# A gated attention and feed-forward kernel in split float32: ten small SBUF tensors declared behind the large ones

## The chip, the cores and the metric

The kernel runs on one core of a Trainium2 chip. The metric is device time in microseconds (us), as the median of three runs. Engines are named as in the profile: PE is TensorE's matmul stream, PEld its weight loads, DVE is VectorE, ACT ScalarE, POOL GpSimd, SP SyncE.

## The reference

32 batches of 128 tokens with 128 features go through one cross-attention block (16 heads of 64, causal) and one quantised feed-forward block, each behind a layer norm and a scalar gate:

```python
# xattn: q from the normed x; k, v from the context; Wq, Wk, Wv are 128 x 1024, Wo 1024 x 128
dots = einsum('bhid,bhjd->bhij', q @ Wq, k @ Wk) * 64 ** -0.5    # then mask, causal, softmax
out = einsum('bhij,bhjd->bhid', softmax(dots), v @ Wv) @ Wo + bo
x = x + tanh(g_xattn) * out
# ffn: both weights fake-quantised to 8 bits plus a rank-16 term; 128 -> 512 -> 128
x = x + tanh(g_ffn) * proj(gelu(fc(layernorm(x))))
```

## The kernel before

Everything stays in SBUF. Each tensor is a block of bytes at the same place in all 128 partitions, and the blocks are laid one behind the other in the order in which the program declares them, each rounded up to a multiple of 32 bytes. The first one, X, starts at byte 16,512.

The work is a software pipeline over slots, one slot for each batch (c in `slot(i, c)`). In a slot TensorE computes the scores of one batch (L822, reads `qk`), turns the probabilities of the batch before it (L837, `prob` against `ident`), projects the heads of the batch before that with `Wo_sb` (L867), and applies probabilities to `v` (L855). Between these stand six jobs that make q, k and v ahead of time. A job of kind "qk" is `project_qk` with six matmuls of 256 columns; one of kind "v" is `project_v` with three matmuls of 512 columns. So a slot has one run of 30 such matmuls in the order qk, qk, v, qk, qk, v: 24 of 256 columns and 6 of 512.

Full float32 accuracy is had from two float32r parts. The layer-normed input and the context (`tT_hi`, `tT_lo`) and the weights (`Wq_hi`, `Wq_lo` and so on) are each split into a high and a low part, and three matmuls are added up in one PSUM bank:

```python
def split3(dst, w_hi, w_lo, m_hi, m_lo):                        # L767
    pe.matmul(dst, w_hi, m_hi, start=True, stop=False)          # L768
    pe.matmul(dst, w_hi, m_lo, start=False, stop=False)         # L769
    return pe.matmul(dst, w_lo, m_hi, start=False, stop=True)   # L770
```

The second argument of `pe.matmul` is the stationary operand, which a weight load (LDWEIGHTS, engine PEld in the profile) brings in; the third is the moving operand, which is read while the matmul runs. In `project_qk` the weights are stationary and `tT` moves. In `project_v` it is the other way round: `tT` is stationary and 512 columns of `Wv` move. The feed-forward block's first layer (`ups`, which also goes through `split3`) has `W1_hi`/`W1_lo` stationary and 512 columns of `tT` moving. The output projection (L867) has `headT` stationary and `Wo_sb` moving; the feed-forward block's second layer (`downs`, L1028) has the hidden values, kept in `v`, stationary and `W2T` moving. In the profile's names the pair behind `<-` stands in alphabetical order, which tells nothing of which operand moves.

The first pair of batches is projected by other code, L918, with the same three matmuls for each bank. Slots run one behind the other: 14 at the start and in a loop of three passes, the rest written out. After the last slot the feed-forward block goes over eight groups of four batches.

The raw weights land by DMA in `prob` and `probT`, and are split from there; `Wo_sb`, `gbias`, `gates`, `Wf`, `bfc` and `factors` are themselves targets of DMAs.

Of the kernel before, what the change touches and what calls it, by code (L numbers as in the profile page):

```python
# [12 lines left out]
P = 128  # L13
# [3 lines left out]
CHUNKS = FF // P  # L17
# [39 lines left out]
def build(nc, x, ctx, mask, g_xattn, g_ffn, Wq, Wk, Wv, Wo, bo, W_fc, b_fc, W_proj, b_proj, lora, out):  # L57
    st = ExitStack()
    with st:
        def sb(name, shape, dt=F32):  # L60
            return st.enter_context(nc.sbuf_tensor(name, shape, dt))
# [18 lines left out]
        rowmin = sb("rowmin", [P, 2, HEADS])  # L80
        rowsum = sb("rowsum", [P, 2, HEADS])
        invsum = sb("invsum", [P, 2, HEADS])
        stats = sb("stats", [P, 4, 6])
        meanvar = sb("meanvar", [P, 4, 2])
        rstd = sb("rstd", [P, 4])
        power = sb("power", [P, 4])
        Wq_hi = sb("Wq_hi", [P, INNER], F32R)
        Wq_lo = sb("Wq_lo", [P, INNER], F32R)
        Wk_hi = sb("Wk_hi", [P, INNER], F32R)
# [1 line left out]
        Wv_hi = sb("Wv_hi", [P, INNER], F32R)  # L91
        Wv_lo = sb("Wv_lo", [P, INNER], F32R)
        Wo_sb = sb("Wo_sb", [P, FEATS, P])
        gates = sb("gates", [P, 2])
        gbias = sb("gbias", [P, 2, P])
        Wf = sb("Wf", [P, 2, FF])
        Wt = sb("Wt", [P, 2, FF])
        W1_hi = sb("W1_hi", [P, FF], F32R)
        W1_lo = sb("W1_lo", [P, FF], F32R)
        W2T = sb("W2T", [P, CHUNKS, P])  # L100
        bfc = sb("bfc", [P, CHUNKS])
        factors = sb("factors", [RANK, 2 * (P + FF)])
        Wl = sb("Wl", [P, 2, FF])
        wabs = sb("wabs", [P, 2])
        wmax = sb("wmax", [2, 1])
        wrow = sb("wrow", [2, P])
        wscale = sb("wscale", [P, 4])

        Afc, BfcT = factors[:, 0:P], factors[:, P:P + FF]
# [984 lines left out]
```

How the kernel before makes its waits and increments, by code:

```python
        @block.sync  # L170
# [17 lines left out]
            sp.dma_start(CT[:, 4 * P:], ctx[:, 4 * P:]).then_inc(ld_c2, 16)  # L188
            sp.dma_start(Wo_sb[:, :, :], Wo.rearrange("p (q d) -> p q d", d=P)).then_inc(ld_wo, 16)
            sp.dma_start(X[:, 6 * P:], x[:, 6 * P:]).then_inc(ld_x2, 16)
            sp.dma_start(maskb[:, 4 * P:], maskb_v[:, 4 * P:].to_broadcast([P, (BATCHES - 4) * P]))\
                .then_inc(ld_mask, 16)
            sp.dma_start(Wf[:, 0, :], W_fc).then_inc(ld_ffn, 16)
            sp.dma_start(Wf[:, 1, :], W_proj).then_inc(ld_ffn, 16)
            sp.dma_start(bfc[:, :], b_fc).then_inc(ld_bfc, 16)
            for c in range(GROUPS - 1):
                sp.wait_ge(f_out, c + 1)
                sp.dma_start(out[:, 4 * c * P:(4 * c + 4) * P], X[:, 4 * c * P:(4 * c + 4) * P])\
                    .then_inc(stored, 16)
            for n in range(2):
                b = BATCHES - 4 + 2 * n
                sp.wait_ge(f_out, GROUPS + n)
                sp.dma_start(out[:, b * P:(b + 2) * P], X[:, b * P:(b + 2) * P]).then_inc(stored, 16)
            sp.wait_ge(stored, 16 * (GROUPS + 1))
# [1 line left out]
        @block.gpsimd  # L208
# [2 lines left out]
            pool.memset(causal[:, :], 0.0).then_inc(consts_set, 1)  # L211
            pool.memset(power[:, :], -0.5).then_inc(consts_set, 1)
            pool.wait_ge(ident_set, 1)
            pool.affine_select(out=ident[:, :], in_=ident[:, :], compare_op=ALU.not_equal, fill=1.0,
# [69 lines left out]
            pair_rstd(0, 1)  # L284
            pool.wait_ge(ln_done, 2)
            pool.wait_ge(ld_c1, 16)
```

## Time and profile before

| what | value |
|---|---|
| median of 3 runs | 453.17 us (452.2 to 453.99) |
| the profiled execution's own time | 453.68 us |
| its span, first to last instruction | 451.9 us |
| granted TensorE clock, mean share of full | 0.996 |
| PE busy / PEld busy | 442.4 us (98%) / 409.1 us (91%) |
| DVE / ACT / POOL busy | 342.3 / 330.1 / 198.8 us |
| chain of work that ended last, PE's share | 93% |

Busy is the union of the times in which an engine has an instruction under way. Two matmuls overlap, so PE's busy time says that it is never empty, not how fast it goes. How fast it goes is read from the distance between two starts, called pitch here. A recorded matmul lasts longer than its pitch, by the time that it takes to get through the array.

### The profile page before, as it was taken

How to read it: one execution, taken by the hardware profiler on the slowest of the kernel's cores; microseconds unless marked ns; L12 is line 12 of the kernel's file. 1: busy time of each engine (PE TensorE's matmuls, PEld its weight loads, DVE VectorE, ACT ScalarE, POOL GpSimd, SP SyncE). 2: the span in 40 equal slices, each digit the busy share in tenths (PEclk: the TensorE clock that was granted, in tenths of full speed). 3: DMA queues.
4: the chain of work that ended last, by engine and by line, in shares of the span. 5: the costliest groups of instructions: out<-in, count | busy, mean ns of one | idle time of the engine just before them, and what ended most of it. 6: DMA issues, size and time to landing. Idle time of an engine off the chain costs nothing.

```text
span 451.9 us, 13485 instructions
## 1 busy us (share of the span) xinstructions
PE 442.4 (98%) x4472; PEld 409.1 (91%) x4472; DVE 342.3 (76%) x1681; ACT 330.1 (73%) x1280; POOL 198.8 (44%) x221
## 2 busy tenths in 40 slices
PE   6989999999999999999999999999999999999997
PEld 5879999999999999999999999999999998899897
DVE  3878878878787878788878787878879889745541
ACT  4698777777777778888877777877777778645531
POOL 2465454435453535353544444464545445413420
PEclk9899999999999999999999999999999999999999
DMA  6910000000000000000000000000000000001101
GB/s 212 396 65 2 1 4 1 1 0 0 0 0 0 0 0 1 2 1 2 2 2 1 3 1 2 2 1 2 1 3 2 2 2 2 1 0 48 43 30 71
DMA packets 4548, 10.31 MB, mean 23 GB/s; under 512 B 896, under 2 KB 1920, under 8 KB 4240
## 3 DMA queue, kind: packets, MB, share of 16 engines
q1 hardware_dynamic: 3744, 8.39, 4.9%
q10 hardware_dynamic: 752, 1.26, 0.8%
q8 instruction: 28, 0.46, 0.4%
q14 instruction: 24, 0.20, 0.1%
HBM read 7.56 MB, written 2.10 MB: 21 GB/s over the span
## 4 chain that ended last, share of the span: by engine, by line
PE 93%; DVE 2%; DMA 2%; issue 1%; POOL 1%; ACTq 0%; ACT 0%; POOLq 0%; DVEq 0%
PE A L822 13%; PE O L855 13%; PE T L837 13%; PE O L867 12%; PE A L768 11%; PE A L770 11%; PE A L769 11%; PE T L1028 6%; DMA prob<-in_L_xattn_Wq 2%; DVE prob L517 1%; POOL prob L236 1%; PE A L776 1%; PE O L997 1%; DVE v L492 1%; PE O L918 0%
## 5 line engine op out<-in xcount | busy, mean ns | idle before, releaser
L236 POOL TENSOR_TENSOR prob<-prob,invsum 128x512 f32<-128x512 f32 x128 | 134.7, 1056 | 191.6 <-DVE invsum L525 191.6
L366 ACT ACTIVATE prob<-prob,rowmin 128x128 f32<-128x128 f32 x512 | 198.4, 396 | 0.0
L517 DVE CUSTOM_DVE_ANT_0 prob<-A,bias 128x128 f32<-128x128 f32 x512 | 113.1, 286 | 17.8 <-PE A L822 17.2
L366 ACT ACTIVATION_READ_ACCUMULATOR prob<-prob,rowmin 128x1 f32 x512 | 100.2, 196 | 0.0
L375 ACT ACTIVATE probT<-T 128x512 f32<-128x512 f32 x64 | 37.7, 589 | 78.1 <-PE T L837 78.0
L837 PE MATMUL T<-ident,prob 128*128 128x128 f32 x512 | 68.8, 276 | 1.1 <-POOL prob L236 1.0
L822 PE MATMUL A<-qk 64*128 64x128 f32 x1024 | 66.0, 278 | 1.4 <-ACT qk L360 0.7
L822 PEld LDWEIGHTS A<-qk 64*128 64x128 f32 x1024 | 59.7, 188 | 7.0 <-issue 5.1
L360 ACT ACTIVATE qk<-A 128x512 f32<-128x512 f32 x120 | 64.3, 586 | 1.0 <-PE A L770 0.6
L855 PEld LDWEIGHTS O<-probT,v 128*64 128x64 f32 x1024 | 55.2, 137 | 9.6 <-issue 8.9
L855 PE MATMUL O<-probT,v 128*64 128x128 f32 x1024 | 63.2, 276 | 0.4 <-DVE tT_lo L712 0.4
L867 PE MATMUL O<-Wo_sb,headT 128*128 128x128 f32 x512 | 62.9, 275 | 0.0
L837 PEld LDWEIGHTS T<-ident,prob 128*128 128x128 f32 x512 | 56.4, 141 | 5.7 <-POOL prob L236 1.8
L492 DVE COPY v<-A 128x512 f32<-128x512 f32 x62 | 42.5, 686 | 24.9 <-PE A L770 23.9
L867 PEld LDWEIGHTS O<-Wo_sb,headT 128*128 128x128 f32 x512 | 60.0, 192 | 0.1
L538 DVE COPY headT<-O 128x512 f32<-128x512 f32 x64 | 43.8, 690 | 11.0 <-PE O L855 9.9
L531 DVE COPY probT<-T 128x512 f32<-128x512 f32 x64 | 43.6, 681 | 2.3 <-PE T L837 2.3
L517 DVE DVE_READ_ACCUMULATOR2_ANT rowmin<- 128x1 f32 x512 | 42.6, 83 | 0.0
L443 ACT ACTIVATE v<-A,bfc 128x512 f32<-128x512 f32 x32 | 21.7, 689 | 22.3 <-PE A L770 22.1
L768 PE MATMUL A<-tT_hi,Wq_hi 128*128 128x256 f32 x120 | 35.9, 300 | 0.0
L768 PE MATMUL A<-tT_hi,Wk_hi 128*128 128x256 f32 x120 | 33.4, 279 | 0.0
L769 PE MATMUL A<-tT_lo,Wq_hi 128*128 128x256 f32 x120 | 33.4, 278 | 0.0
(163 smaller groups left out, 735.9 us busy)
## 6 DMA issues: line engine op xcount, KB each, us to landing
CT<-in_ctx SPq DMA_DIRECT2D x1, 1792.0 KB, 11.5
out<-X SPq DMA_DIRECT2D x7, 256.0 KB, 2.0
X<-in_x SPq DMA_DIRECT2D x1, 1664.0 KB, 15.5
prob<-in_L_xattn_Wk SPq DMA_DIRECT2D x2, 256.0 KB, 4.8
prob<-in_L_xattn_Wq ACTq DMA_DIRECT2D x2, 256.0 KB, 7.8
Wo_sb<-in_L_xattn_Wo SPq DMA_DIRECT2D x1, 512.0 KB, 12.1
maskb<-in_mask_BxS_bf SPq DMA_DIRECT2D x1, 448.0 KB, 15.9
CT<-in_ctx SPq DMA_DIRECT2D x2, 128.0 KB, 5.5
```

The lines of the kernel that those rows point to most:

```text
L236: pool.tensor_tensor(pr, pr, invsum[:, c % 2, 4 * g:4 * g + 4].unsqueeze(2) .to_broadcast([P, 4, P]), ALU.mult).then_inc(prob_done, 1)
L360: act.activation(qk[:, c % 2, j], bank[:, :].rearrange("p (a t) -> p a t", a=2), ACT.Copy).then_inc(qk_out, 1)
L366: e = act.activation(prob[:, c % 2, h, :], prob[:, c % 2, h, :], ACT.Exp, bias=rowmin[:, c % 2, h:h + 1], scale=-1.0, accum_out=rowsum[:, ...
L492: dve.tensor_copy(v[:, c % 2, w // 2, 512 * (w % 2):512 * (w % 2) + 512], bank[:, :])\
L517: m = dve.tensor_tensor_reduce(prob[:, c % 2, h, :], A[g][:, n * P:n * P + P], bias[:, c % 2, :], 1.0, FMAX, ALU.add, ALU.min, rowmin[:, c ...
L768: pe.matmul(dst, w_hi, m_hi, start=True, stop=False)
L769: pe.matmul(dst, w_hi, m_lo, start=False, stop=False)
L770: return pe.matmul(dst, w_lo, m_hi, start=False, stop=True)
L822: m = pe.matmul(A[2 * (j // 4) + e][:, j % 4 * P:j % 4 * P + P], qk[rows, par, j, 0, q], qk[rows, par, j, 1, q], start=True, stop=True)
L837: t = pe.transpose(T[g % 2][:, n * P:n * P + P], prob[:, c % 2, 4 * g + n, :], ident[:, :])
L855: m = pe.matmul(O[j // 4][DH * e:DH * e + DH, j % 4 * P:j % 4 * P + P], v[:, par, r, col:col + DH], probT[:, place(j, e), :], start=True, ...
L867: m = pe.matmul(O0[:, 0:P], headT[:, j * P:j * P + P], Wo_sb[:, j, :], start=(j == 0), stop=(j == FEATS - 1))
```

## The change

Only the declarations are in another order. Six small tensors (`stats`, `meanvar`, `rstd`, `power`, `gates`, `bfc`) leave their places between the large ones and join `wabs`, `wmax` and `wscale` at the end; `wrow`, the tenth, goes just ahead of them, because its row of 512 bytes is as wide as the large ones' slices.

```diff
         invsum = sb("invsum", [P, 2, HEADS])
-        stats = sb("stats", [P, 4, 6])
-        meanvar = sb("meanvar", [P, 4, 2])
-        rstd = sb("rstd", [P, 4])
-        power = sb("power", [P, 4])
         Wq_hi = sb("Wq_hi", [P, INNER], F32R)
...
         Wo_sb = sb("Wo_sb", [P, FEATS, P])
-        gates = sb("gates", [P, 2])
         gbias = sb("gbias", [P, 2, P])
...
         W2T = sb("W2T", [P, CHUNKS, P])
-        bfc = sb("bfc", [P, CHUNKS])
         factors = sb("factors", [RANK, 2 * (P + FF)])
         Wl = sb("Wl", [P, 2, FF])
+        wrow = sb("wrow", [2, P])
+
+        stats = sb("stats", [P, 4, 6])
+        meanvar = sb("meanvar", [P, 4, 2])
+        rstd = sb("rstd", [P, 4])
+        power = sb("power", [P, 4])
+        gates = sb("gates", [P, 2])
+        bfc = sb("bfc", [P, CHUNKS])
         wabs = sb("wabs", [P, 2])
         wmax = sb("wmax", [2, 1])
-        wrow = sb("wrow", [2, P])
         wscale = sb("wscale", [P, 4])
```

No instruction is added, removed or moved on any engine, and no shape, wait or transfer is other than before. What changes is where the tensors begin. This follows from the sizes in the declarations: `stats` to `power` take 96 + 32 + 32 + 32 = 192 bytes with the rounding, `gates` 32 more, `bfc` 32 more.

| tensor | start before | modulo 512 | start after | modulo 512 |
|---|---|---|---|---|
| X, CT, ident, xn, tT_hi, tT_lo, qk, v, prob, probT, headT | 16,512 ... 139,392 | 128 | the same | 128 |
| Wq_hi, Wq_lo, Wk_hi, Wk_lo, Wv_hi, Wv_lo | 144,064 ... 164,544 | 192 | 192 lower | 0 |
| Wo_sb | 168,640 | 192 | 168,448 | 0 |
| W1_hi, W1_lo, W2T | 181,984 ... 186,080 | 224 | 224 lower | 0 |
| factors, Wl | 188,160, 193,280 | 256 | 256 lower | 0 |
| stats, meanvar, rstd, power | 143,872 ... 144,032 | 0 ... 160 | 197,632 ... 197,792 | 0 ... 160 |

So against the operand that it is paired with, a split attention weight begins 64 bytes further on before, and 384 bytes further on (or 128 short of the next multiple of 512) after. For `W1` and `W2T` the 64 is a 96. All slices that the matmuls take of these tensors begin at multiples of 512 bytes within them, save the halves of a head's 64 columns in `v`.

## Rows read from the trace of the kernel before

**Rows 1.** The page: span, and busy time of each engine.

```profile
span 451.9 us, 13485 instructions
PE 442.4 (98%) x4472; PEld 409.1 (91%) x4472; DVE 342.3 (76%) x1681; ACT 330.1 (73%) x1280; POOL 198.8 (44%) x221
```

**Rows 2.** The page: the chain that ended last, by engine and by line.

```profile
PE 93%; DVE 2%; DMA 2%; issue 1%; POOL 1%; ACTq 0%; ACT 0%; POOLq 0%; DVEq 0%
```

**Rows 3.** Busy time by stretch: one slot; x is the number of instructions.

```profile
core 0: us, PE busy (x) PEld busy (x) DVE busy (x) ACT busy (x) POOL busy (x), PEclk, DMA share, GB/s
42.00:53.70 11.70, 11.70 (x128) 10.87 (x126) 9.07 (x50) 9.12 (x39) 4.83 (x5) 1.00 0.01 2
```

**Rows 4.** Groups of PE by line and shape: xcount, busy us, mean ns of one.

```profile
L867 PE MATMUL O<-Wo_sb,headT 128*128 128x128 f32 x512 | 62.9, 275 | 0.0
L768 PE MATMUL A<-tT_hi,Wq_hi 128*128 128x256 f32 x120 | 35.9, 300 | 0.0
L769 PE MATMUL A<-tT_lo,Wq_hi 128*128 128x256 f32 x120 | 33.4, 278 | 0.0
L1028 PE MATMUL T<-W2T,v 128*128 128x128 f32 x256 | 29.7, 275 | 0.0
L768 PE MATMUL A<-Wv_hi,tT_hi 128*128 128x512 f32 x62 | 24.6, 396 | 0.0
L770 PE MATMUL A<-Wv_hi,tT_lo 128*128 128x512 f32 x62 | 24.5, 396 | 0.0
L769 PE MATMUL A<-Wv_lo,tT_hi 128*128 128x512 f32 x62 | 24.3, 392 | 0.0
...
L769 PE MATMUL A<-tT_lo,W_hi 128*128 128x512 f32 x32 | 12.7, 396 | 0.0
L770 PE MATMUL A<-tT_hi,W_lo 128*128 128x512 f32 x32 | 12.6, 394 | 0.0
...
L918 PE MATMUL A<-tT_lo,Wq_hi 128*128 128x256 f32 x2 | 0.6, 276 | 0.0
...
L769 PE MATMUL T<-Wv_lo,tT_hi 128*128 128x512 f32 x1 | 0.4, 391 | 0.0
```

**Rows 5.** PE in order of time, slot at 255 us: start us, length us.

```profile
255.68 0.28 PE L770 MATMUL A<-tT_hi,Wq_lo 128*128 128x256 f32 x1
...
256.85 0.40 PE L768 MATMUL A<-Wv_hi,tT_hi 128*128 128x512 f32 x1
...
257.56 0.28 PE L768 MATMUL A<-tT_hi,Wq_hi 128*128 128x256 f32 x1
```

**Rows 6.** The same, two slots later.

```profile
279.38 0.28 PE L770 MATMUL A<-tT_hi,Wq_lo 128*128 128x256 f32 x1
...
280.51 0.39 PE L768 MATMUL A<-Wv_hi,tT_hi 128*128 128x512 f32 x1
...
281.20 0.28 PE L768 MATMUL A<-tT_hi,Wq_hi 128*128 128x256 f32 x1
```

**Rows 7.** The same, feed-forward block: `ups`, nine starts.

```profile
419.35 0.39 PE L768 MATMUL A<-tT_hi,W_hi 128*128 128x512 f32 x1
...
421.22 0.39 PE L770 MATMUL A<-tT_hi,W_lo 128*128 128x512 f32 x1
```

**Rows 8.** The same, first pair of batches at the start of the kernel.

```profile
12.12 0.41 PE L918 MATMUL T<-tT_hi,Wq_hi 128*128 128x256 f32 x1
...
14.26 0.41 PE L918 MATMUL O<-tT_lo,Wk_hi 128*128 128x256 f32 x1
```

**Rows 9.** Busy time and granted clock (the 0.50) in that stretch.

```profile
12.10:14.20 2.10, 2.10 (x12) 2.10 (x11) 2.07 (x7) 1.44 (x3) 1.08 (x1) 0.50 0.86 356
```

**Rows 10.** `Wo_sb`: its transfer and its first reader.

```profile
L189 SPq DMA_DIRECT2D Wo_sb<-in_L_xattn_Wo x1: 537/537/537, 7.8 to 7.8; - x1
L639 DVE TENSOR_SCALAR Wo_sb<-Wo_sb,gates x1: 719/719/719, 34.2 to 34.2; 128x1024 f32<-128x1024 f32 x1
...
DMA to landing us min/median/max: 12.1/12.1/12.1
```

## The prediction

> **What bounds the kernel now.** I read the page's busy times and its chain first. PE is busy 98% of the span [rows 1] and makes up 93% of the chain that ended last [rows 2], so a nanosecond saved or lost on TensorE is one on the kernel. The view by stretches says the same of a slot in the middle: PE is busy for all 11.70 us of 42.00 to 53.70, DVE for 9.07 and ACT for 9.12 [rows 3]. DVE and ACT thus have some 2.5 us of room in a slot, far more than this change can take out of one.
>
> The next question is how fast the matmuls follow one another, since that is all that an address could alter. A recorded matmul is longer than its pitch, so I take pitches from starts in the view in order of time, and averages from the view by line and shape. In the slot at 255 us ten matmuls of 256 columns lie between the starts 255.68 and 256.85: 117 ns each. Two slots later ten such, with operands of the same kind and at the same offsets modulo 512, lie between 279.38 and 280.51: 113 ns each [rows 5, 6]. The three matmuls of 512 columns behind them take 0.71 us (237 each) in the one and 0.69 us (230 each) in the other. So these matmuls have two paces, and there is nothing between them that waits. Of the 28 slots in the steady stretch, from the one that starts at 42 to the one at 361, I count 14 whose first half of the run goes at the long pitch; the second half is at 113 after its first few matmuls in every slot. The feed-forward block's eight pitches from 419.35 to 421.22 average 234 [rows 7].
>
> That the loss belongs to the full clock is seen in the first pair of batches. There ten pitches of 256 columns between 12.12 and 14.26 are 214 ns each [rows 8] at a granted clock of 0.50 [rows 9], that is 107 ns worth at full clock. The same matmul costs 6 ns more than that at the short pitch and 10 at the long one. Something that streams at the full clock loses a few cycles to something, and its phase can decide between 113 and 117.
>
> **The change part by part.** It removes and adds no instruction. What it does is to turn the distance between the two operands of each `split3` from 64 to 384 modulo 512 (`W1` from 96 to 384), and from 64 and 96 to the same for `Wo_sb` and `W2T`.
>
> *Moved transfers and small tensors.* The DMA into `Wo_sb` lands 12.1 us after its issue at 7.8, that is at 19.9, and its reader runs at 34.2 [rows 10]; 14 us cover it. The small statistics operands are as wide as before and start at the same offsets modulo 512. Both cost nothing; if the cover were gone, a transfer later by 1 us would cost PE at most that 1 us, once.
>
> *The matmuls of 256 columns.* There are 6 x 120 in the slots and 48 in the first pair, 768. A pitch of 113 goes with a record of 276, the lowest group mean (the difference is 163 ns). The groups' means are 278 (one 279; one 300, which holds each run's opening and of which I count 2 ns as the others) [rows 4]. All at the short pitch would save at most 2 x 768 = 1.6 us.
>
> *The matmuls of 512 columns.* `project_v` has 186 in three groups of 62, means 396, 396 and 392, against 391 for the one that ran quickest [rows 4]: (5 + 5 + 1) x 62 = 0.7 us. `ups` has 96, of which 64 have means 396 and 394; the other 32 open jobs, and I take 5 for them: (5 + 3 + 5) x 32 = 0.4 us.
>
> *The matmuls of 128 columns with Wo_sb and W2T.* 512 and 256 of them, mean 275 in both groups [rows 4], one at distance 64 and one at 96. They are bound by the weight load and don't care which distance it is. I take 0.
>
> *The sum.* If all `split3` matmuls go at the pace of the best ones, that is 1.6 + 0.7 + 0.4 = 2.7 us. The least that a switch of all slots to the short pitch gives is 14 slots times (1.88 - 1.82) us [rows 5, 6] = 0.8 us. I take the middle, 1.7. The profiled execution took 453.68 (span 451.9 and 1.8 around it), so it would take 452.0; it lies 0.5 above the median, and from the median the sum is 453.17 - 1.7 = **451.5 us**.
>
> Why any shift to the short pitch? Because the longer pitch shows that two streams meet, and the moved weights meet them elsewhere. Why no more? Because distances of 0 (a job of v ends by loading `Wq` at 192 while `Wv` at 192 moves), 64 and 96 are all in the trace already and none shows a pace outside the two. A distance of 384 is shown nowhere, hence the width of the range.
>
> TensorE streams a matmul's columns at 2.4 GHz plus about 2.5 ns each, the Trainium skill says (TensorE: Matmul & The Clock Gate, Back-to-back issue gap). By that a matmul of 256 columns would take 109 ns and one of 512 216 ns, against the 113 and 230 that these rows show at best; if the change brought all of them there, an estimate from the Trainium skill is (115 - 109) x 768 + (232 - 216) x 282 = 9.1 us less, 444. No row has such a pitch, and the sum does without it.
>
> **The rivals.**
>
> *No change at all.* Weight load and moving operand never meet in SBUF, the paces are set by something else (a phase between sequencer and array), and addresses are idle. For it: the two paces occur with the same offsets [rows 5, 6], and distances 64 and 96 give the same 275 [rows 4]. Against it: nothing else is seen that differs between the two slots. The time is 453.2. The Trainium skill stands on this side: PE has two independent read ports, and loading the next weights takes no bandwidth from the running matmul (TensorE: Matmul & The Clock Gate, Step-by-step: what each phase is for). By the Trainium skill the sum is 0.
>
> *Faster by more: the loss itself goes.* The distance of 384 keeps the two streams apart, and pitches drop below 113 and 230. The floor for 256 columns is the pitch of the 128-column matmuls with the same weight load, 275 - 163 = 112, so (278 - 275) x 768 = 2.3 us; for 512 columns it is the half-clock pace, 2 x 107 = 214 against a mean of 395 - 163 = 232, so 18 x 282 = 5.1 us; and 2 to 3 ns on the 768 with `Wo_sb` and `W2T` are up to 2.3 us. All of it is 9.7 us, 443.5. Half of it, 4.9 us, is my value for this case: **448.3**. For it: the 107 at half clock. Against it: the moving operand of q, k and `ups` is `tT`, which stays where it is, and a matmul of 512 columns loses as much in its second half (230 - 113 = 117), where no weight load runs beside it.
>
> *Slower: the long pitch everywhere.* The place is the same 960 matmuls and the `ups`. If the new distance makes the streams meet in every phase, all runs go at 117 and 237: (117 - 115) x 768 + (237 - 232) x 282 = 1.5 + 1.4 = 2.9 us, **456.1**. It decides from the point where more than 21 of 28 slots go at the long pitch. A pace worse than any seen (a weight load and a stream fully one behind the other) has no row; one more step of 4 ns would be 3 us again, 459.
>
> **How the numbers follow.** About 0.5% (2.3 us) is what a measurement of this kernel tells from no change; its three runs spread over 0.4%. Chances: the shift to the short pitch 0.36, nearly all of it within 0.5%, a fifth beyond (the full 2.7 us); no change 0.16; the loss itself goes 0.29; slower 0.19, an eighth of it within 0.5%. So faster 0.29 + 0.07 = 0.36, slower 0.17, same 0.47. The time is the likeliest case's, 451.5, with a range of its own from 450.5 to 452.4. The range for all reaches to 446.5 below, where about a third of the case at 448.3 is left out, and to 456.5 above, just past the long pitch everywhere.
>
> **What would show it.** Right: in the changed kernel's view in order of time the ten matmuls behind a run's second take 1.13 us in each slot, the group means of the 256-column matmuls fall from 278 to 276, those of `Wo_sb` and `W2T` stay at 275, and no engine waits more than now. No change: the same 14 of 28 slots are long. Faster by more: 512-column records fall below 391, or the 275 falls. Slower: 281 and above as the groups' mean. I would be wrong most simply if a distance of 384 has a pace that neither 0 nor 64 nor 96 has.

## The result, and the profile after

The changed kernel takes 456.58 us (median of 5 runs, 455.54 to 456.73) against 453.89 for the kernel before (5 runs, 452.2 to 454.18). The ratio is 1.0061, with a 95% interval of [1.0041, 1.0081]: slower by 0.6%, 2.7 us. The prediction said 451.5 with a range from 446.5 to 456.5, and put its largest chance, 0.47, on a change of less than 0.5%; slower had 0.17.

The page of the changed kernel, span and busy times, to be held against [rows 1]:

```profile
span 454.9 us, 13485 instructions
PE 447.8 (98%) x4472; PEld 414.0 (91%) x4472; DVE 342.3 (75%) x1681; ACT 330.6 (73%) x1280; POOL 198.8 (44%) x221
```

The span is 3.0 us longer and PE's busy time 5.4. DVE and POOL have not moved by 0.1 us, ACT by 0.5, and the counts are the same. The chain that ended last has 94% on PE. So no other engine became slower, and PE has no wait that it did not have before. The groups by line and shape of the changed kernel (lines are one higher than in [rows 4]) say which matmuls it is:

```profile
L868 PE MATMUL O<-Wo_sb,headT 128*128 128x128 f32 x512 | 62.9, 275 | 0.0
...
L769 PE MATMUL A<-tT_hi,Wq_hi 128*128 128x256 f32 x120 | 36.3, 302 | 0.0
L771 PE MATMUL A<-tT_hi,Wk_lo 128*128 128x256 f32 x120 | 34.0, 283 | 0.0
L769 PE MATMUL A<-tT_hi,Wk_hi 128*128 128x256 f32 x120 | 33.9, 283 | 0.0
L770 PE MATMUL A<-tT_lo,Wk_hi 128*128 128x256 f32 x120 | 33.9, 282 | 0.0
L770 PE MATMUL A<-tT_lo,Wq_hi 128*128 128x256 f32 x120 | 33.7, 281 | 0.0
L771 PE MATMUL A<-tT_hi,Wq_lo 128*128 128x256 f32 x120 | 33.6, 280 | 0.0
...
L769 PE MATMUL A<-Wv_hi,tT_hi 128*128 128x512 f32 x62 | 24.6, 396 | 0.0
L771 PE MATMUL A<-Wv_hi,tT_lo 128*128 128x512 f32 x62 | 24.5, 395 | 0.0
L770 PE MATMUL A<-Wv_lo,tT_hi 128*128 128x512 f32 x62 | 24.4, 393 | 0.0
...
L771 PE MATMUL A<-tT_hi,W_lo 128*128 128x512 f32 x32 | 12.6, 395 | 0.0
L770 PE MATMUL A<-tT_lo,W_hi 128*128 128x512 f32 x32 | 12.6, 395 | 0.0
```

Five groups of 256 columns went from 278 (one 279) to 280 to 283, on average from 278.2 to 281.8. The sixth went from 300 to 302. Everything else stands: 396, 395 and 393 for `Wv`, 395 for `W1`, 275 for `Wo_sb`. The sum is 600 x 3.6 + 120 x 2 = 2.4 us in the slots.

The same is seen in the time between the first and the last of the 28 slots of the steady stretch. Each begins its run of projections with this matmul (start us, length us); first the kernel before, then the changed one:

```profile
41.99 0.36 PE L768 MATMUL A<-tT_hi,Wq_hi 128*128 128x256 f32 x1
...
361.75 0.36 PE L768 MATMUL A<-tT_hi,Wq_hi 128*128 128x256 f32 x1
```

```profile
42.49 0.36 PE L769 MATMUL A<-tT_hi,Wq_hi 128*128 128x256 f32 x1
...
364.77 0.37 PE L769 MATMUL A<-tT_hi,Wq_hi 128*128 128x256 f32 x1
```

That is 319.8 us before and 322.3 after, 2.5 us more; from the last of these slots to the end both take 90.1 us. The other 0.5 us of the 3.0 lie ahead of the first one, and I don't put them down to the change. How that part goes differs between executions: for a while the first pair of batches takes 213 ns for each matmul of 256 columns, 15 of them from 11.48 us on in the trace before (granted clock 0.50 in its view from 12 to 14 us) and 24 from 8.94 us on in the changed one (whose view has 1.00 there), and over all kernels traced here the first of the 28 slots begins at 40.6 to 42.8 us.

In order of time, the slot at 257 us of the changed kernel (start us, length us), to be held against [rows 5, 6]:

```profile
257.86 0.28 PE L771 MATMUL A<-tT_hi,Wq_lo 128*128 128x256 f32 x1
...
259.05 0.39 PE L769 MATMUL A<-Wv_hi,tT_hi 128*128 128x512 f32 x1
...
259.74 0.28 PE L769 MATMUL A<-tT_hi,Wq_hi 128*128 128x256 f32 x1
```

Ten pitches take 1.19 us, 119 ns each, where the kernel before had 117 or 113. The three of 512 columns take 0.69, as in the quicker of the two slots before. The pace of 113 is gone: it holds for a whole half of a run in no slot any more.

### The profile page after: what moved, and what is told of

It reads as the page before. It is cut to its first block, busy times and chain, and to the rows that moved or that the text cites. A ratio compares the mean times of both kernels' runs of the same rounds, so it can differ in the third digit from the quotient of the medians.

```text
span 454.9 us, 13485 instructions
## 1 busy us (share of the span) xinstructions
PE 447.8 (98%) x4472; PEld 414.0 (91%) x4472; DVE 342.3 (75%) x1681; ACT 330.6 (73%) x1280; POOL 198.8 (44%) x221
## 4 chain that ended last, share of the span: by engine, by line
PE 94%; DVE 2%; issue 1%; POOL 1%; DMA 1%; ACTq 0%; POOLq 0%; DVEq 0%
PE A L823 13%; PE O L856 13%; PE T L838 13%; PE O L868 12%; PE A L769 11%; PE A L771 11%; PE A L770 11%; PE T L1029 6%; DVE prob L518 1%; DMA factors<-in_lora 1%; PE O L919 1%; POOL prob L237 1%; PE A L777 1%; PE O L998 1%; PE T L919 1%
## 5 line engine op out<-in xcount | busy, mean ns | idle before, releaser
L367 ACT ACTIVATION_READ_ACCUMULATOR prob<-prob,rowmin 128x1 f32 x512 | 98.3, 192 | 0.0
L771 PE MATMUL A<-tT_hi,Wk_lo 128*128 128x256 f32 x120 | 34.0, 283 | 0.0
```

Of the source, the lines that this page charges most:

```text
L367: e = act.activation(prob[:, c % 2, h, :], prob[:, c % 2, h, :], ACT.Exp, bias=rowmin[:, c % 2, h:h + 1], scale=-1.0, accum_out=rowsum[:, ...
```

## The experiments

All kernels below are the changed one with padding bytes somewhere among its tensors; each ratio is to executions of the kernel before that were timed beside it. "Distance" is the start of a weight minus the start of `tT_hi`, modulo 512 (for e13_d80 modulo 256). The last three columns come from one profiled execution of each kernel. "Record" is the mean length over the five groups of 256 columns without the one that opens the runs. "Pitch" is the mean distance between the starts of two matmuls of 256 columns in the 28 slots, behind the first two of each run. "28 slots" is the time from the start of the first to the start of the last of them.

| run | distance of Wq, Wk | median us | ratio to before, interval | record, ns | pitch, ns | 28 slots, us |
|---|---|---|---|---|---|---|
| before | 64 | 453.42 to 453.89 | 1 | 278.2 | 115.1 | 319.8 |
| changed | 384 | 456.58 | 1.0061 [1.0041, 1.0081] | 281.8 | 118.7 | 322.3 |
| e2_d0 | 0 | 456.18 | 1.0056 [1.0038, 1.0074] | 282.2 | 119.0 | 322.4 |
| e10_d32 | 32 | 455.27 | 1.0033 [1.0020, 1.0047] | 281.4 | 118.5 | 321.6 |
| e1_d64 | 64 | 453.53 | 1.0005 [0.9994, 1.0017] | 278.0 | 115.2 | 319.8 |
| e13_d80 | 80 | 456.15 | 1.0067 [1.0042, 1.0091] | 281.4 | 118.8 | 322.2 |
| e8_d96 | 96 | 456.76 | 1.0074 [1.0057, 1.0091] | 280.8 | 118.7 | 322.3 |
| e3_d128 | 128 | 456.25 | 1.0056 [1.0035, 1.0076] | 281.6 | 118.7 | 322.3 |
| e15_d160 | 160 | 456.96 | 1.0085 [1.0054, 1.0116] | 281.8 | 120.1 | 322.8 |
| e4_d256 | 256 | 456.35 | 1.0055 [1.0033, 1.0077] | 282.2 | 119.1 | 322.4 |
| e12_d320 | 320 | 453.43 | 1.0007 [0.9992, 1.0023] | 278.2 | 115.2 | 319.8 |
| e5_d448 | 448 | 455.46 | 1.0038 [1.0024, 1.0051] | 279.4 | 117.8 | 321.6 |
| e16_d224 | 480 | 454.98 | 1.0040 [1.0027, 1.0052] | 279.2 | 117.2 | 321.1 |

The record follows the pitch, but not to the nanosecond: the difference, 163 in the rows of the prediction, is 162 at 448 and at 160.

**The distance, and not the place of the small tensors.**

```diff
         invsum = sb("invsum", [P, 2, HEADS])
+        pad = sb("pad", [P, 192], mybir.dt.uint8)
         Wq_hi = sb("Wq_hi", [P, INNER], F32R)
```

> The changed kernel with 192 bytes of padding ahead of Wq_hi: the ten small tensors stay at the end, the weights begin 64 modulo 512 from the split inputs, as before (W1 and W2T at 64 too, where they were at 96). Theory A (the pitch of the split matmuls hangs on that distance): mean pitch of the 256-column matmuls back from 119 to 115, time back to 453.3 to 454.3. Rival B (where the small tensors lie, or what DVE, ACT and POOL do with them, costs the time): stays at 456.0 to 457.2 with a pitch of 119. Rival C (the pitch is a matter of phase that any shift of a layout re-draws): some pitch between 113 and 120 with no tie to the distance.

It took 453.53 us, ratio 1.0005. The small tensors are still at the end, and the kernel is as fast as before, with the same records:

```profile
L770 PE MATMUL A<-tT_hi,Wq_hi 128*128 128x256 f32 x120 | 35.9, 299 | 0.0
L770 PE MATMUL A<-tT_hi,Wk_hi 128*128 128x256 f32 x120 | 33.4, 278 | 0.0
L771 PE MATMUL A<-tT_lo,Wq_hi 128*128 128x256 f32 x120 | 33.4, 278 | 0.0
```

So rival B falls. The other three of this set have 128, 256 and 384 in place of the 192.

> The changed kernel with 128 bytes of padding ahead of Wq_hi: distance 0 modulo 512. Theory A in the form that two streams that start at the same place collide: pitch above 119, time over 457; in the form that only distances well away from 0 do, 113 to 115 and 452.5 to 454. Rival B: 456.0 to 457.2 and 119. Rival C: anything from 113 to 120 with two paces in turn from slot to slot.

> The changed kernel with 256 bytes of padding ahead of Wq_hi: distance 128 modulo 512. Theory A: a value between those of its neighbours 64 (115) and 256, so 114 to 118 and 453 to 456. Rival B: 456.0 to 457.2. Rival C: no order among the distances.

> The changed kernel with 384 bytes of padding ahead of Wq_hi: distance 256 modulo 512. Theory A: it lies between 128 and 384; if the loss rises steadily from 64 to 384, pitch 117 to 118 and 455 to 456; if 384 is a peak of its own, 113 to 115 and 453. Rival B: 456.0 to 457.2. Rival C: no order among the distances.

All three were slow: 456.18, 456.25 and 456.35. My theory that a course runs from good at 64 to bad at 384 got 128 wrong, and also the guess that 256 may be good. What spoke first of a period is that distance 0 has the records of distance 256. This is 0:

```profile
L770 PE MATMUL A<-tT_hi,Wk_hi 128*128 128x256 f32 x120 | 33.9, 283 | 0.0
L772 PE MATMUL A<-tT_hi,Wk_lo 128*128 128x256 f32 x120 | 33.9, 282 | 0.0
...
L770 PE MATMUL A<-Wv_hi,tT_hi 128*128 128x512 f32 x62 | 24.8, 400 | 0.0
L771 PE MATMUL A<-Wv_lo,tT_hi 128*128 128x512 f32 x62 | 24.6, 397 | 0.0
L772 PE MATMUL A<-Wv_hi,tT_lo 128*128 128x512 f32 x62 | 24.2, 390 | 0.0
```

At 256 the five groups of 256 columns and the three of `Wv` have the same eight means. And 384 has nearly those of 128: 281, 280, 283, 282, 283 against 281, 280, 282, 282, 283.

**Distance, or the address itself, or another tensor.**

```diff
+        front_pad = sb("front_pad", [P, 64], mybir.dt.uint8)
         X = sb("X", [P, BATCHES * P])
...
+        pad = sb("pad", [P, 192], mybir.dt.uint8)
         Wq_hi = sb("Wq_hi", [P, INNER], F32R)
```

> The kernel with distance 64 (192 bytes of padding ahead of Wq_hi), and every tensor of it 64 bytes further on: tT at 192 modulo 512, the weights at 256, so at 0 modulo 256, where they lie in the changed kernel. Theory A1 (what counts is the distance between weights and split inputs, modulo 256 as the runs so far have it): pitch 115, 453.3 to 454.3. Rival A2 (what counts is where the weights begin in themselves): pitch 119, 456.0 to 456.9.

453.72, ratio 1.0004 [0.9993, 1.0016], records of 278, and 319.8 us for the 28 slots: the weights' own place doesn't matter.

```diff
+        pad_a = sb("pad_a", [P, 64], mybir.dt.uint8)
         tT_hi = sb("tT_hi", [P, 2, 4 * P], F32R)
         tT_lo = sb("tT_lo", [P, 2, 4 * P], F32R)
+        pad_b = sb("pad_b", [P, 192], mybir.dt.uint8)
         qk = sb("qk", [P, 2, FEATS, 2, 2 * P])
```

> The changed kernel with tT_hi and tT_lo alone set 64 bytes further on (64 bytes of padding ahead of them, 192 behind): their distance to the weights is 64 modulo 256, while that of the weights to xn, prob and v modulo 256 is as in the changed kernel. Theory A1: pitch 115, 453.3 to 454.3. Rival E (the weights collide with another tensor, read or written by ACT, DVE or POOL at the same time): 119, 456.0 to 456.9.

453.41, ratio 1.0006 [0.9992, 1.0019]. Here the loss was taken back from the other side, by moving only the inputs, and rival E falls with it. One relative of it is left: moving `tT` also moves where other engines write it. The trace of the changed kernel settles that. Between 257 and 262 us, where ten pitches take 1.19 us, only PE's loads and matmuls touch `tT_hi` or `tT_lo`, and the pitch is the long one all the same. In e9_tT all six groups are as before; three of them:

```profile
L771 PE MATMUL A<-tT_hi,Wq_hi 128*128 128x256 f32 x120 | 36.0, 300 | 0.0
L772 PE MATMUL A<-tT_lo,Wq_hi 128*128 128x256 f32 x120 | 33.4, 278 | 0.0
L771 PE MATMUL A<-tT_hi,Wk_hi 128*128 128x256 f32 x120 | 33.4, 278 | 0.0
```

**Which matmuls.**

```diff
+        pad = sb("pad", [P, 192], mybir.dt.uint8)
         Wq_hi = sb("Wq_hi", [P, INNER], F32R)
...
+        pad_v = sb("pad_v", [P, 320], mybir.dt.uint8)
         Wv_hi = sb("Wv_hi", [P, INNER], F32R)
```

> The changed kernel with only Wq and Wk at distance 64 (192 bytes ahead of Wq_hi, 320 ahead of Wv_hi, so that Wv, Wo_sb, W1 and W2T stay at 384). Theory A1: the loss of the change lies in the 768 matmuls of 256 columns, so all of it comes back: pitch 115 to 116 there, 453.2 to 454.2. Rival D (a good part is in the 512-column matmuls, of Wv or W1, and in how they hand over to the next): 454.5 to 456.

453.67, ratio 1.0010 [0.9998, 1.0022], and 320.0 us for the 28 slots: but for 0.3 us, which the interval doesn't tell from nothing, all of the loss comes back with `Wq` and `Wk` alone, while `Wv`, `Wo_sb`, `W1` and `W2T` stay at 384. Rival D falls.

**Which two streams meet.** Padding between the high and the low weights of q and k puts the low ones at distance 0 modulo 256 and leaves the high ones at 64:

```diff
+        pad = sb("pad", [P, 192], mybir.dt.uint8)
         Wq_hi = sb("Wq_hi", [P, INNER], F32R)
+        pad_a = sb("pad_a", [P, 192], mybir.dt.uint8)
         Wq_lo = sb("Wq_lo", [P, INNER], F32R)
+        pad_b = sb("pad_b", [P, 64], mybir.dt.uint8)
         Wk_hi = sb("Wk_hi", [P, INNER], F32R)
+        pad_c = sb("pad_c", [P, 192], mybir.dt.uint8)
         Wk_lo = sb("Wk_lo", [P, INNER], F32R)
+        pad_d = sb("pad_d", [P, 64], mybir.dt.uint8)
         Wv_hi = sb("Wv_hi", [P, INNER], F32R)
```

> Wq_hi and Wk_hi at distance 64 modulo 256, Wq_lo and Wk_lo at distance 0, Wv and the rest at 64. Two forms of theory A1. L: the load of the next weights, which runs beside the matmul, meets that matmul's moving operand; the low weights are loaded beside the second matmul of the three, so the pitch from the second to the third start is the long one (118 to 121) and the others stay near 113 to 116. O: a matmul meets its own stationary operand; then the third one, which uses the low weights, has the long pitch. Either way a third to a half of the 3 us comes: 454 to 456. If the pace is a lock over the whole run, all three are at 118 and the time is over 455.5.

456.96, ratio 1.0083 [1.0066, 1.0100], more than I expected, and by its median more than with all four weights at 0 (1.0056 [1.0038, 1.0074]; the intervals touch). The groups of this kernel (L774 is the first matmul of the three, L775 the second, L776 the third, with the low weights):

```profile
L775 PE MATMUL A<-tT_lo,Wk_hi 128*128 128x256 f32 x120 | 34.2, 285 | 0.0
L775 PE MATMUL A<-tT_lo,Wq_hi 128*128 128x256 f32 x120 | 34.0, 284 | 0.0
L776 PE MATMUL A<-tT_hi,Wk_lo 128*128 128x256 f32 x120 | 33.9, 282 | 0.0
L776 PE MATMUL A<-tT_hi,Wq_lo 128*128 128x256 f32 x120 | 33.8, 281 | 0.0
L774 PE MATMUL A<-tT_hi,Wk_hi 128*128 128x256 f32 x120 | 33.7, 281 | 0.0
```

The second matmul became the longest, 284 and 285, where it has 282 with all four weights at 0. It doesn't use the low weights; they are loaded while it streams. This is what form L said, and O had put the longest on the third. Over the 28 slots the mean pitch behind the first, second and third matmul is 119, 122 and 118 ns; with all four at 0 it is 119, 119 and 119, in the kernel before 115, 115 and 115. In order of time, in the second half of the run at 102 us, the second pitch is the wide one too (0.13 against 0.12):

```profile
103.98 0.28 PE L774 MATMUL A<-tT_hi,Wk_hi 128*128 128x256 f32 x1
104.10 0.29 PE L775 MATMUL A<-tT_lo,Wk_hi 128*128 128x256 f32 x1
104.23 0.28 PE L776 MATMUL A<-tT_hi,Wk_lo 128*128 128x256 f32 x1
104.35 0.28 PE L774 MATMUL A<-tT_hi,Wq_hi 128*128 128x256 f32 x1
```

But the other matmuls became slower as well (281 and 282 against 278), though the loads that start with them are at 64. One bad load in three is enough to push the whole run off its quick pace. How it does that isn't shown: a load is recorded at 0.19 us, more than one pitch, so it reaches into the next matmul too. Nor does this one kernel leave no rival to L. Its padding also changes the distance from a high weight to its low one, which is a multiple of 512 in the kernel before, so two loads that follow one another stand differently too. The counterpart, with only the high weights at 0, was not run.

**Period, width, and the other distances.** For 448, 96, 32, 320, 160 and 480 the padding ahead of `Wq_hi` is 64, 224, 160, 448, 288 and 96 bytes; for 80 it is 192, and each of the four tensors of `Wq` and `Wk` also begins four floats into a wider one (the first of the four is shown):

```diff
-        Wq_hi = sb("Wq_hi", [P, INNER], F32R)
...
+        pad = sb("pad", [P, 192], mybir.dt.uint8)
+        Wq_hi = sb("Wq_hi", [P, INNER + 64], F32R)[:, 4:4 + INNER]
...
```

> The changed kernel with 64 bytes of padding ahead of Wq_hi: distance 448 modulo 512, which is 192 modulo 256, the one multiple of 64 that is not measured yet. If odd multiples of 64 are the good ones: pitch 115 or less, 452.5 to 454. If 64 is good for itself alone, with 0, 128 and 192 as the bad ones: 118 to 120 and 456 to 457.

> The changed kernel with 224 bytes of padding ahead of Wq_hi: distance 96. Theory A1 with steps of 64 bytes: as 64 or between 64 and 128, pitch 113 to 117, 452.5 to 455. If the two paces at 64 come from being near an edge, 96 may be all short: 113, 452. Rival: 96 is as slow as 128, 119 and 456.

> The changed kernel with 160 bytes of padding ahead of Wq_hi: distance 32, between 0 (pitch 119) and 64 (115). With steps of 64 bytes it is as one of its neighbours; with a steady course 117 and 455; all short (113) would be 452.

> The changed kernel with 448 bytes of padding ahead of Wq_hi: distance 320 modulo 512, which is 64 modulo 256. If the period is 256 bytes (0 and 256 gave the same pitches, and so did 128 and 384), this is the kernel before once more: pitch 115, half of the slots with a long first half, 453.3 to 454.3. If the period is 512 and that was chance: 117 to 120 and over 455.

> Wq and Wk, high and low, at distance 80 modulo 256 from the split inputs (Wv and the rest at 64), by way of four more floats ahead of each. If the good distance is as wide as one 32-byte step (64 to 95): 115 and 453.5 to 454.5, or all short and 452.5. If 64 is good because it is a multiple of 64: 118 and 456, as 96 gave 118.7 and 456.8.

> The changed kernel with 288 bytes of padding ahead of Wq_hi: distance 160 modulo 512. If the loss is the rule and 64 the one exception: 118 to 120, 455.5 to 457. If there is a second good distance between 128 and 192: 113 to 115, 452.5 to 454.

> The changed kernel with 96 bytes of padding ahead of Wq_hi: distance 480 modulo 512, which is 224 modulo 256. If the loss is the rule and 64 the one exception: 118 to 120, 455 to 457. If there is a second good distance: 113 to 115, 452.5 to 454.

320 is 64 again, in time (453.43) and in each of these records; this is its first group of the five and `Wv`'s first:

```profile
L770 PE MATMUL A<-tT_hi,Wk_hi 128*128 128x256 f32 x120 | 33.4, 279 | 0.0
...
L770 PE MATMUL A<-Wv_hi,tT_hi 128*128 128x512 f32 x62 | 24.6, 396 | 0.0
```

With 0 and 256, 64 and 320, 128 and 384 that makes three pairs that agree, each within 0.1 us over the 28 slots, so the period is 256 bytes as far as these pairs tell. Within it, 64 was the one good distance of the nine measured (0, 32, 64, 80, 96, 128, 160, 192, 224; the last two as 448 and 480). It is narrow: 16 bytes further on, the loss is there in full. 32, 192 and 224 lose less than the others, 0.3% to 0.4%, and 1.3 to 1.9 us over the 28 slots instead of 2.4 to 3.0. So 192 and 224 met neither of the two cases that I had expected for them, no loss or all of it. At 32 the time came where a steady course had it, 455.3, with a pitch above the 117 of that course. None of the 15 kernels is faster than the one before beyond its interval, so there is no better version to show.

## Why the prediction was wrong

*What held.* PE is what bounds the kernel, and what the matmuls lost the kernel lost: 2.4 us are in the records of the slots, against 2.5 between the first and the last of the 28. That moved transfers and small tensors cost nothing is shown by e1_d64. `Wo_sb` and `W2T` stayed at 275 at every distance, though that their load bounds them no run tests. That the loss belongs to the quick pace of the first pair agrees with the changed kernel, whose slow pitches there are 213 as before. That the distance of the two streams matters also holds. That the two paces before were a sign of it isn't shown: they are there at the best distance too.

*The step that failed* is the one that gave the 256-column matmuls a gain of up to 1.6 us (2 x 768 ns is in fact 1.5) and a direction to the whole: "Because the longer pitch shows that two streams meet, and the moved weights meet them elsewhere." Their pitch went to 119, not to 113, and the slots lost 2.4 us. That it could not get worse rested on the next step: "Because distances of 0 [...], 64 and 96 are all in the trace already and none shows a pace outside the two." The distances were there, but never in the matmuls in question. A distance of 0 stood at the end of a job of v, once in three matmuls of 512 columns; 96 stood in `ups`, also 512 columns, and 64 and 96 with matmuls of 128 columns. A load of 128 x 128 is recorded at 0.19 us in all of them, which is more than the pitch of 256 columns, 0.12, and less than that of 512, 0.23. In those of 256 the experiments find every distance but 64 slow: at 0 the records are 282, at 96 281. I carried rows of one shape over to another, and took for granted that the present distance was an ordinary one. It was the best of nine. That the moved weights meet them "elsewhere" was no ground for a direction at all. The last sentence of the prediction had named this way of being wrong, a pace at 384 that neither 0 nor 64 nor 96 has.

*The sizes.* For the 512-column ones, 0.7 + 0.4 us of gain were put down, and they moved by nothing (394.7 on average both before and after for `Wv`, 395 for `ups`). The forecast was a step of -1.7 us from 453.17; measured is +2.7 from 453.89.

*The rivals.* The one that ends slower was nearest: the long pitch everywhere, 456.1 by its sum, against 456.58 measured. Its place was right for q and k; its pace was 119 rather than 117, so 2.4 us where it had 1.5, and the 1.4 us that it put on the 512-column matmuls did not come. That its 2.9 us are near the 2.7 measured is thus in part luck. The upper end of the range, 456.5, was built on it and fell short by 0.1; by the base of the prediction, 453.17, the measured ratio would give 455.9, inside it. So the edge of the range says little, and the direction is what was wrong. The rival of no change rested on the streams not meeting at all; that two independent read ports let the next weights load at no cost to the running matmul is what the Trainium skill says (TensorE: Matmul & The Clock Gate, Step-by-step: what each phase is for). For matmuls of 128 columns in plain float32 (`Wo_sb`, `W2T`) the runs agree, 275 at each distance. For 256 columns of float32r they don't: the mean record moves between 278 and 282 with nothing changed but the distance of the two operands, and the measurement decides. The rival in which the loss itself goes was met by no distance. Nor did any bring the 109 and 216 ns behind the estimate of 444: the mean pitches are 115 ns or more, and those of `Wv`'s three matmuls behind a run's first twelve 230 or more.

*What stays open.* The runs show that the distance of the loaded from the streaming operand sets the pace, that distances 256 bytes apart act alike, and that one bad load in three spoils a run. That the load meets the stream beside it, and not its own matmul, rests on e11_lo0 alone. Which of the two is made to wait, why 64 alone is good and why half of the slots still take 117 there, they don't show.

## What to carry to other kernels

When TensorE is the bound and each matmul has a load of its own beside it that is recorded as longer than the pitch, as the ones of 256 columns have here, the addresses of the two can be part of the schedule: try a few paddings, in steps of 32 bytes over 256, and read the pitch, not only the time. Before any change that moves tensors, write down the distances that it alters, and expect that a tuned kernel may sit on a good one by luck; 32 bytes more or less ahead of the weights cost 0.7% and 0.3% here. And rows bear on a question only in the shape in which it is asked.

## What the runs showed of the hardware

For float32r matmuls of 128 x 256 with a load of 128 x 128 beside each, the mean pitch is 115 ns at a distance of 64 modulo 256 between loaded and streaming operand, 117 at 224, 118 at 192, and 119 to 120 at 0, 32, 80, 96, 128 and 160 (118.5 to 120.1). Matmuls of 512 columns of the same kind hardly follow (records of 390 to 402 in single groups, 394 to 397 on average for `Wv`), and those of 128 columns in plain float32 not at all (275 throughout). At the slow pace of the first pair of batches, 213 ns for 256 columns, the kernel before and the changed one are the same. The busy times of DVE, ACT and POOL stayed within 1.1 us of one another over all these kernels.
